# Down-projection weights loaded in two places, one x buffer fewer, weightings two steps later: a two-layer transformer on eight cores

**Profiler page.** How to read it: one execution, slowest core, us unless ns; L and a number is a source line. 1 busy time by engine, 2 the same in 40 slices (tenths; PEclk the granted TensorE clock), 3 DMA queues, 4 the chain that set the end, 5 groups by cost and what they waited for, 6 DMA issues and landing times. The chain is left out here.

```text
span 2453.0 us, 42938 instructions; the slowest of 8 cores (2421.8 to 2453.0 us)
## 1 busy us (share of the span) xinstructions
PE 2115.5 (86%) x13024; PEld 824.7 (34%) x13024; DVE 1946.8 (79%) x2660; ACT 1561.0 (64%) x1948; POOL 221.8 (9%) x236
## 2 busy tenths in 40 slices
PE   3489999999987399988998999998775999999998
PEld 1243333233322134432232233222332444444444
DVE  4769999999999277859999987772665888777776
ACT  1249999999999144438888888897552433333333
POOL 1000000000000000000000000000321222222221
PEclk9899999999999699999999999999886999888889
DMA  9360222012100922223434323242864000000000
GB/s 180 108 129 1 43 43 43 25 19 43 34 1 1 120 74 82 78 61 104 113 112 112 102 88 81 72 106 79 238 206 90 20 33 36 35 18 35 21 33 27
DMA packets 119132, 174.66 MB, mean 71 GB/s; under 512 B 71392, under 2 KB 75488, under 8 KB 118768
## 3 DMA queue, kind: packets, MB, share of 16 engines
q1 hardware_dynamic: 79584, 148.84, 21.1%
q0 software_dynamic: 39328, 23.08, 7.1%
HBM read 136.11 MB, written 44.70 MB: 74 GB/s over the span
## 5 line engine op out<-in xcount | busy, mean ns | idle before, releaser
L550 DVE TENSOR_TENSOR a_msk<-a_psS,a_emask 128x1024 f32<-128x1024 f32 x512 | 586.1, 1216 | 15.5 <-PE a_psS L713 14.8
L637 ACT ACTIVATE a_ebf<-a_msk 128x1024 bf16<-128x1024 f32 x512 | 530.2, 1052 | 29.8 <-DVE a_msk L550 3.1
L642 ACT ACTIVATE a_ebf<-a_psS 128x1024 bf16<-128x1024 f32 x512 | 502.8, 1027 | 53.6 <-PE a_psS L713 44.5
L712 PE MATMUL a_psS<-a_qb,a_kb 64*128 64x512 bf16 x1024 | 392.3, 383 | 71.5 <-ACT a_ebf L642 39.1
L723 PE MATMUL a_pA<-a_ebf,c_v_all 128*64 128x512 bf16 x1024 | 397.5, 388 | 17.1 <-ACT a_ebf L637 16.7
L724 PE MATMUL a_pA<-a_ebf,c_v_all 128*64 128x512 bf16 x1024 | 399.0, 390 | 0.0
L713 PE MATMUL a_psS<-a_qb,a_kb 64*128 64x512 bf16 x1024 | 396.6, 388 | 0.0
L729 PE MATMUL a_pB<-a_ebf,c_ones 128*64 128x512 bf16 x1024 | 391.1, 382 | 0.0
L728 PE MATMUL a_pB<-a_ebf,c_ones 128*64 128x512 bf16 x1024 | 389.4, 380 | 0.9 <-ACT a_lsum L626 0.4
L682 PE MATMUL a_pj<-c_u_fm,c_wqk 128*64 128x512 bf16 x960 | 332.8, 394 | 25.8 <-DVE a_kb L534 10.0
L684 PE MATMUL a_pj<-c_u_fm,c_wqk 128*64 128x512 bf16 x960 | 334.9, 396 | 0.0
(11 more groups left out here) (163 smaller groups left out, 3274.7 us busy)
## 6 DMA issues: line engine op xcount, KB each, us to landing
xs<-r_xt SPq DMA_DIRECT2D x32, 512.0 KB, 2.9
a_emask<-a_gtab SPq DMA_DIRECT2D x16, 992.0 KB, 9.4
p_wch<-f_wg SPq DMA_DIRECT2D x22, 512.0 KB, 5.0
p_wch<-f_wu SPq DMA_DIRECT2D x22, 512.0 KB, 5.2
p_wch<-f_wd SPq DMA_DIRECT2D x32, 352.0 KB, 4.0
r_xt<-x SPq DMA_DIRECT2D x16, 512.0 KB, 4.1
r_xt<-xs SPq DMA_DIRECT2D x16, 512.0 KB, 4.2
f_xt<-xs SPq DMA_DIRECT2D x16, 512.0 KB, 3.3
```

The source lines that it names most:

```text
L550: v.tensor_tensor(m3, p3, e3, ALU.mult).then_inc(mk, 1)
L637: s.activation(out=ebf[g % NE][:], in_=msk[g % NM][:], func=AF.Exp).then_inc(ex, 1)
L642: s.activation(out=ebf[g % NE][:], in_=psS[g % 2][:], func=AF.Exp, scale=np.float32(0.125)).then_inc(ex, 1)
L712: pe.matmul(psS[g % 2][:, 0:512], k[0:64, ksl], q[0:64, qsl], start=True, stop=True, tile_position=(0, 0))
```

**Starting point.**

| | before |
|---|---|
| time, median of 3 (lowest to highest) | 2434.57 us (2429.22 to 2434.94) |
| profiled execution, its own time | 2454.78 us |
| its span on the slowest core | 2453.0 us (cores 2421.8 to 2453.0) |
| busy TensorE / VectorE / ScalarE / GpSimd | 2115.5 / 1946.8 / 1561.0 / 221.8 us |
| attention stages | first about 190 to 850 us, second about 1000 to 1702 us |
| second projection stage | about 1702 to 1843 us |
| last FFN | from 1843 us |

**Computes.**

```python
# x: (8, 2048, 1024); per core (2048, 1024); 16 heads of 64
def L0_attn(x):   # input: layernorm(x)
    scores = (q @ k.T / 8) * decay_mask        # per head: mix of decay ** |i - j|
    return softmax(scores) @ v @ Wo.T + bo
def L0_ffn(x):    # fp6 blocks of 32 along the inputs, of x and of the weight
    return dequant(quant(x)) @ dequant(quant(W)).T + bias
def L1_attn(x):   # input: layernorm(x); no mask
    y = x + softmax(q @ k.T / 8) @ v @ Wo.T + bo
    return layernorm(y) * gamma + beta
def L1_ffn(x):    # fp4 blocks of 16, of x, of the three weights and of h
    h = silu(fp4(x) @ fp4(w_gate).T) * (fp4(x) @ fp4(w_up).T)      # 1024 -> 2816
    return fp4(h) @ fp4(w_down).T                                  # 2816 -> 1024
x = x + L0_attn(layernorm(x)); x = x + L0_ffn(layernorm(x))
x = x + L1_attn(layernorm(x)); x = x + L1_ffn(layernorm(x))
```

**Modification.** Ten of down's 22 chunks are now loaded by transposing DMAs in the second attention, one behind each of ten weight units, from the fifth unit after down's last; for this the units of down come first. The other twelve are loaded at the start of the last FFN, and `rows1` loads none. The 22 chunks lie in two pieces of SBUF. `rows1` has four x buffers instead of five. In the first attention the weighting of a block stands behind the fifth mask of the next block (`kc == 4`) instead of behind the third.

```diff
--- before.py
+++ after.py
@@ -26,7 +26,11 @@
 
 
 SB_LOW, SB_END = 16512, 229344
-WD_AT = SB_END - (NI * D + 2 * NC * I_DIM) * 2
+ND = 12
+DN_AT = SB_END - (NI * D + 2 * NC * I_DIM) * 2
+WG_AT = DN_AT + ND * D * 2
+DN2_AT = WG_AT + NC * I_DIM * 2
+WU_AT = DN2_AT + (NI - ND) * D * 2
 
 
 class Space:
@@ -76,6 +80,8 @@
         self.eye_d = nc.inline_tensor(np.eye(128, dtype=BFNP), name="eye_bf")
         self.qk_in = [nc.alloc_semaphore(f"qk_weights_in{i}") for i in range(2)]
         self.bn = Tally(nc, "half_statistics")
+        self.wdT = [Space(nc, "c_", DN_AT)("wd0", [128, ND * D], BF16),
+                    Space(nc, "c_", DN2_AT)("wd1", [128, (NI - ND) * D], BF16)]
         self.wo_in = [nc.alloc_semaphore(f"wo_in{i}") for i in range(2)]
         self.w_loaded = nc.alloc_semaphore("ffn_weights_in")
         self.w_turned = nc.alloc_semaphore("ffn_weights_turned")
@@ -212,7 +218,7 @@
         sp.dma_start(out=self.wch[i % 4][:, 0:ww],
                      in_=w.ap()[c * 128:(c + 1) * 128, s0:s0 + ww]).then_inc(self.loaded[i % 4], 16)
 
-    def sync_units(self, sp):
+    def sync_units(self, sp, turn, nturn, first):
         n = len(self.units)
         for i in range(3):
             self.load(sp, i)
@@ -223,6 +229,11 @@
             sp.wait_ge(self.quantised, i + 1)
             sp.dma_start(out=s.ap()[c * 128:(c + 1) * 128, s0:s0 + ww],
                          in_=self.wqb[i % 4][:, 0:ww]).then_inc(self.stored[i % 4], 16)
+            if first + 4 <= i < first + 4 + nturn:
+                if i == first + 4:
+                    for b in range(4):
+                        sp.wait_ge(self.stored[b], 16 * len(range(b, i + 1, 4)))
+                turn(sp, i - first - 4)
 
     def sync_end(self, sp):
         for b in range(4):
@@ -321,10 +332,10 @@
     prep = Prep(nc, "p0_", cm.wo_at, [(f0_w, f0_stg, NC, D, D)], D, quant_fp6, 32)
     heads(nc, dv, "a0_", 0, cm, dA, x0, prep)
     rows0(nc, cm, dA, dC, x0, x2, f0_stg, f0_b)
-    prep = Prep4(nc, "p1_", SB_END - 42 * 1024, [(f1_wg, stg_g, NI, D, D), (f1_wu, stg_u, NI, D, D),
-                                                 (f1_wd, stg_d, NC, I_DIM, 704)])
+    prep = Prep4(nc, "p1_", SB_END - 42 * 1024, [(f1_wd, stg_d, NC, I_DIM, 704), (f1_wg, stg_g, NI, D, D),
+                                                 (f1_wu, stg_u, NI, D, D)])
     heads(nc, dv, "a1_", 1, cm, dC, x2, prep)
-    weights = rows1(nc, cm, dC, x2, x3, (stg_g, stg_u, stg_d))
+    weights = rows1(nc, cm, dC, x2, x3, (stg_g, stg_u))
     ffn1(nc, cm, x3, y, stg_d, weights)
     return nc
 
@@ -354,6 +365,8 @@
     bq, bk = sb("bq", [128, NC], F32), sb("bk", [128, NC], F32)
     qkb = [[sb(f"{n}b{i}", [128, T], BF16) for i in range(2)] for n in "qk"]
     ebf = [sb(f"ebf{i}", [128, 1024], BF16) for i in range(NE)]
+    if layer == 1:
+        assert sb.at + 2 * 512 * 4 <= DN2_AT
     lsum, rec = sb("lsum", [128, 512], F32), sb("rec", [128, 512], F32)
     if layer == 0:
         lst = sb("lst", [128, 2 * 16], F32)
@@ -452,7 +465,12 @@
             for hp in range(NHP):
                 load_emask(sp, hp)
         else:
-            prep.sync_units(sp)
+            def turn(sp, n):
+                c = ND + n
+                sp.dma_start(out=cm.wdT[1][:, n * D:(n + 1) * D], in_=prep.units[0][1].ap()[:, c * 128:(c + 1) * 128],
+                             transpose=True).then_inc(cm.w_loaded, 16)
+
+            prep.sync_units(sp, turn, NI - ND, 4 * NC)
             prep.sync_end(sp)
 
     def vector_heads(v):
@@ -548,7 +566,7 @@
                 if g >= NM:
                     v.wait_ge(ex, g - NM + 1)
                 v.tensor_tensor(m3, p3, e3, ALU.mult).then_inc(mk, 1)
-                if kc == 2 and g >= 16:
+                if kc == 4 and g >= 16:
                     weigh(g // 16 - 1)
         else:
             v.wait_ge(c_in, 32)
@@ -987,16 +1005,15 @@
     def sem(name):
         return nc.alloc_semaphore("r1_" + name)
 
-    NX, NS, NPT = 5, 4, 4
+    NX, NS, NPT = 4, 4, 4
     attn, ones, wo, lst, eye = cm.attn, cm.ones, cm.wo[1], cm.lst, cm.eye
     gb = sb("gb", [128, 2 * D], F32)
     xt = [sb(f"xt{i}", [128, D], F32) for i in range(NX)]
     wrow = [sb(f"wrow{i}", [128, D], BF16) for i in range(NS)]
     yv = [sb(f"y{i}", [128, D], F32) for i in range(2)]
     lst2 = Space(nc, "r1_", SB_LOW + 7168)("lst2", [128, 2 * 16], F32)
-    wsp = Space(nc, "f1_", WD_AT)
-    wdT, wgT, wuT = wsp("wdT", [128, NI * D], BF16), wsp("wgT", [128, NC * I_DIM], BF16), wsp("wuT", [128, NC * I_DIM], BF16)
-    first_down = -(-(sb.at - WD_AT) // (2 * D))
+    assert sb.at <= WG_AT
+    wgT, wuT = (Space(nc, "f1_", at)(name, [128, NC * I_DIM], BF16) for at, name in ((WG_AT, "wgT"), (WU_AT, "wuT")))
     po = [ps(f"po{i}", [128, 1024]) for i in range(2)]
     ptr = [ps(f"ptr{i}", [128, 1024], BF16) for i in range(NPT)]
 
@@ -1007,7 +1024,6 @@
 
 
     gates = [(w, stg, r) for r in range(NI) for w, stg in ((wgT, stgs[0]), (wuT, stgs[1]))]
-    downs = list(range(first_down, NI))
 
     def share(t):
         return range(min(3 * t, len(gates)), min(3 * t + 3, len(gates)))
@@ -1023,10 +1039,6 @@
             if n >= NS:
                 sp.wait_ge(turned, n - NS + 1)
             sp.dma_start(out=wrow[n % NS][:], in_=stg.ap()[r * 128:(r + 1) * 128, :]).then_inc(row_in[n % NS], 16)
-
-        def down(c):
-            sp.dma_start(out=wdT[:, c * D:(c + 1) * D], in_=stgs[2].ap()[:, c * 128:(c + 1) * 128],
-                         transpose=True).then_inc(cm.w_loaded, 16)
 
         load(0)
         sp.dma_start(out=gb[:], in_=dram["gb"].ap().broadcast_to([128, 2 * D])).then_inc(gb_in, 16)
@@ -1039,8 +1051,6 @@
                 load(t + NX - 1)
             for n in share(t + 1):
                 rows(n)
-            if t < len(downs):
-                down(downs[t])
             sp.wait_ge(xo, t + 1)
             sp.dma_start(out=y_d.ap()[t * 128:(t + 1) * 128, :], in_=xt[t % NX][:]).then_inc(st[t % NX], 16)
         for i in range(NX):
@@ -1139,7 +1149,7 @@
         block.scalar(scalar_r1)
         block.tensor(tensor_r1)
     ctx.close()
-    return wdT, wgT, wuT, first_down
+    return wgT, wuT
 
 
 
@@ -1183,7 +1193,7 @@
         return nc.alloc_semaphore("f1_" + name)
 
     NQ = 8
-    wdT, wgT, wuT, first_down = weights
+    (wgT, wuT), first_down = weights, ND
     eye, mh = cm.eye, sb("mh", [128, 1], F32)
     lst = sb("lst", [128, 2 * 16], F32)
     xt = [sb(f"xt{i}", [128, D], F32) for i in range(3)]
@@ -1224,7 +1234,7 @@
         load(sp, 0)
         load(sp, 1)
         for ic in range(first_down):
-            sp.dma_start(out=wdT[:, ic * D:(ic + 1) * D], in_=stg_d.ap()[:, ic * 128:(ic + 1) * 128],
+            sp.dma_start(out=cm.wdT[0][:, ic * D:(ic + 1) * D], in_=stg_d.ap()[:, ic * 128:(ic + 1) * 128],
                          transpose=True).then_inc(wd_in[ic // 4], 16)
         for t in range(NT):
             if t + 2 < NT:
@@ -1484,9 +1494,10 @@
             if k == 0 and t:
                 pe.wait_ge(ad, t)
             for ic in range(i0 // 128, i1 // 128):
+                wd, w0 = (cm.wdT[0], ic * D) if ic < ND else (cm.wdT[1], (ic - ND) * D)
                 for fs in range(2):
                     inst = pe.matmul(pd[:, fs * 512:(fs + 1) * 512], hqT[m % 3][:, ic * 128 - i0:ic * 128 - i0 + 128],
-                                     wdT[:, ic * D + fs * 512:ic * D + (fs + 1) * 512],
+                                     wd[:, w0 + fs * 512:w0 + (fs + 1) * 512],
                                      start=(ic == 0), stop=(ic == NI - 1))
             inst.then_inc(dn, 1)
 
```

**Predicted.** It took VectorE and ScalarE as almost level in the first attention, and store landing as setting much of the second projection stage's step. Sum: 2434.6 - 8 - 6 = 2420.6, say 2421 us; range 2403 to 2438.

**Effect.** The kernel needs nearly the same time, 0.47% less.

| | before | after |
|---|---|---|
| time, median of 9 (lowest to highest) | 2431.43 us (2429.05 to 2436.68) | 2422.29 us (2417.33 to 2589.52) |
| median of the undisturbed executions | 2431.4 us (all 9) | 2420.1 us (6 of 9) |
| ratio, with its 95% interval | | 0.9953 (0.9939 to 0.9967) |

The kernel is faster by 0.47%, 11.4 us of 2431.4. In some executions of every kernel here the cores of one die, or of both, run at a lower granted clock and end later, in the profiled one after cores 0 to 3 and in the profiled one before cores 4 to 7: the ratios and the times called undisturbed leave such executions out, rows of after are from core 4, and stages are compared on the four undisturbed cores of each.

What follows compares the result with a forecast made beforehand.

Steps and rivals of the forecast that it cites:

- the larger term: First attention: weighting two masks later removes at most 23 us of wait; after a buffer wait returns, 8 us kept.
- the smaller term: Second projection stage: nine transposing loads leave SyncE's queue, about 12 us of issue; half counted, 6 us.
- What was put at 0: Ten transposing loads in the second attention, and twelve instead of thirteen in the last FFN: 0 us.
- The way to the other side: Second attention's end: wide units pushed there, VectorE falls behind, loses 14 us and 10 more, 2445 us; slower: 0.10.
- four buffers leave the same wait for the store before: Second projection stage: four x buffers instead of five leave the wait for the store before unchanged.

Runs made afterwards that it cites:

- the weighting alone: Kernel before, with only the weighting moved from behind the third to behind the fifth mask: 2422.48 us, ratio 0.9969 (0.9951 to 0.9986).
- the loads alone: Changed kernel with the weighting back behind the third mask, keeping moved loads, unit order and four x buffers: 2424.57 us, ratio 0.9990 (0.9967 to 1.0013).

**Why the prediction was right.**

**What happened.** The change made the kernel 11.4 us faster (ratio 0.9953, 0.9939 to 0.9967; undisturbed medians 2431.4 and 2420.1 us), and it came from two stages. Moving the weighting gave the larger part: the first attention went from 628.6 to 622.2 us, and with the weighting alone the kernel was 6.0 us faster by the undisturbed medians (ratio 0.9969, 0.9951 to 0.9986). Taking nine transposing loads out of the second projection stage gave 4.2 us there in the end, 139.4 to 135.2. The forecast was a gain of 8 + 6 us, to 2421. Time and direction were right, and so was the mechanism of the larger term; the smaller term came near for a reason that was not the one given.

**The weighting: right, with the size of 8 us put a little high.** The prediction said that VectorE's wait for the reciprocal, 0.75 us a block, would not simply vanish: two masks further on, VectorE would need the buffer that an exponential behind the reciprocal frees, and 0.6 us would come back. The trace after has just that wait, 0.61 and 0.65 us in the two blocks shown, in front of the mask before the weighting. The 0.6 us were worked out on a block that had waited 0.84 us, which left 0.25. Over the blocks the wait was 18.7 / 25 = 0.75 us before and 14.9 / 27 = 0.55 us after, so 0.20 us were kept; times 31 blocks that is 6.2 us, and the stage shows 6.4. That the buffer causes it was tested by itself: with a fourth mask buffer the wait was gone and the first attention took 608.1 us, another 14 us less. So the weighting's new place was not the limit; the number of buffers was.

**The transposing loads: near in size, by luck in part.** The prediction counted half of 12 us, because the wait for the landing of the store before sets much of a tile's step. It took this from a store past the last of the nine loads whose x load followed no sooner than with them; by its own rows it followed after 6.4 us instead of 6.8. A wait that the loads do not change is no reason to halve: the store of a finished tile, its landing, the x load into the buffer that it frees, the row loads of gate's and up's weights and the transposing load follow each other on one queue, so issue time taken out of that chain should count nearly in full. It did. From the second to the ninth store, seven steps with one transposing load each, the stage took 66.5 us before and 58.3 after (65.7 with the weighting alone, 58.1 with the loads alone), while those seven loads had taken 9.5 us of issue: 8.3 us of gain for 9.5 of issue. Taking out the first two of the nine gave next to nothing; up to the second store it was 25.4 us before and 25.5 after (25.5 with the weighting alone, 24.7 with the loads alone). About half of that was lost again later: from the ninth store to the last finished tile, where no transposing load had stood, the stage took 47.5 us before and 51.5 after (47.0 with the weighting alone, 50.8 with the loads alone). That loss of 4 us was in no term of the prediction.

The total of the waits for a landing, 58.8 us before and 67.4 after, looks as if 8.6 of 13.1 us of issue had come back there. It holds 11 waits before and 12 after, of 5.35 and 5.62 us, so only 3 us of it are longer waits.

That the chain sets the tile's 8.3 us was tested: with the row loads issued ahead of the x load and its wait, in an otherwise unchanged kernel, the stage took 107.6 us instead of 135.2. In the changed kernel SyncE's queue stood 66.9 us on core 4 in front of the x loads, and every row load behind them stood with it. The Trainium skill says on the page DMA: Bandwidth & Descriptors, section "Anatomy of one DMA — SWDGE (gpsimd) path", that DMA engines do not wait on semaphores and that such a wait is held by the sequencer that issues. That section describes DMAs issued by GpSimd; for SyncE's queue the trace agrees, with these 66.9 us.

**What was put at 0.** The ten transposing loads in the second attention cost nothing there that shows: 607.6 us before, 606.8 after. The way to the other side, that the wide weight units at that stage's end would put VectorE behind, did not come. The fifth x buffer may not have been free. The prediction said that four buffers leave the same wait for the store before; that holds for 11 x loads, but a twelfth now waits too, and the step in which it waits went from 6.3 us to 8.5 (7.3 with the weighting alone, 8.3 with the loads alone). This lies inside the 4 us that the last tiles lost. What causes the whole of them stays open: no run has five x buffers without the transposing loads. The last FFN, with twelve loads instead of thirteen, was 584.5 us instead of 587.2. On eight cores each it was 584.0 with the loads alone and 587.1 with the weighting alone, but the single cores overlap (582.7 to 586.5 and 583.4 to 590.6), so those 2.7 us point to the change without showing it.

**What is less certain.** With the loads alone the kernel's time came out at a ratio of 0.9990 (0.9967 to 1.0013), which does not tell 5 us from none, though the undisturbed medians lie 4.4 us apart. The loads' part rests on the stage times and on the times between the stores.

**What to carry to other kernels.**

Before moving an instruction away from a wait, go on by one turn through the ring of buffers: the engine that was late is still late, and the next thing it releases may be the buffer you now reach first. Here one more buffer was worth 14 us where the move was worth 6. On a queue that issues in order, look for what stands behind a wait for a landing: putting independent loads ahead of that wait brought 27.6 us in a stage where deleting nine loads had brought 4. And when a total of waits grows, count the waits before calling them longer: here the total grew by 8.6 us, of which one added wait made up more than half.

**What was not expected of the hardware.**

With the row loads issued first, TensorE's granted clock in the second projection stage was 1.00 in the 70 us shown, the upper of its two levels (2.4 GHz), where it had been 0.90 with the change, a mean of the two levels. Over the cores it was 0.95 to 1.00 with the row loads first and 0.88 to 0.90 on the four undisturbed cores after. After (core 4), and then with the rows first (core 3), in the form of the stretches above:

```profile
1720.00:1790.00 70.00, 55.24 (x357) 28.17 (x363) 43.65 (x51) 37.86 (x50) 20.61 (x9) 0.90 0.69 223
```

```profile
1720.00:1790.00 70.00, 64.23 (x463) 32.50 (x462) 58.02 (x68) 49.64 (x67) 26.57 (x12) 1.00 0.89 280
```

The columns are busy time of TensorE's matmuls and weight loads, VectorE, ScalarE and GpSimd, granted clock, DMA share and GB/s. TensorE was busy for 64 of 70 us instead of 55, idle for 6 instead of 15, and did 463 matmuls instead of 357. So part of the 27.6 us may be the clock's, which the expectation of 10 to 20 us had not counted; no run separates the two.
